# Third graph sum on TensorE and VectorE: the next unit's table entry is read between the products, one wait moves, and the convolution's bias becomes one product

## What was changed

On TensorE the read of the next unit's entry into a register moves from the end of a unit into the 14 products of each visit, behind the eighth; it is now done in every visit, and not once for each unit. TensorE's wait for `added` ahead of the products goes. VectorE's wait for `added` moves from ahead of the addition to ahead of the one-hot. The convolution's bias is one product over three partitions in place of three products over one partition; VectorE prepares its three parts, one to a partition, in ten operations in place of five at the stage's start.

```diff
-            bg3 = sb(ctx, "bg3", [1, 3, D], BF16)
+            bg3 = sb(ctx, "bg3", [3, D], BF16)
+            bgp = sb(ctx, "bgp", [3, 2, D], BF16)
+            third_one = sb(ctx, "third_one", [3, 3], F32)
...
-                sp.dma_start(res[0:1, 0, :], bg.rearrange("(a n) -> a n", a=1)).then_inc(s["bias_in"], 16)
+                sp.dma_start(res[0:3, 0, :], bg.partition_broadcast(3)).then_inc(s["bias_in"], 16)
...
                             wait_alone(pe, s["oh_ready"], v + 1, s["fence_pe"])
-                            wait_alone(pe, s["added"], v + 1, s["fence_pe"])
...
                                         start=(c == 0 and m == 0), stop=(c == Q - 1 and m == 1))
+                                if c == Q // 2 and m == 1:
+                                    load_ahead(ahead_unit, unit(pe, u + 1))
                             last.then_inc(s["mm_done"], 1)
                             pe.reg_mov(at_visit, v + 1)
                         pe.reg_mov(at_unit, u + 1)
-                        load_ahead(ahead_unit, unit(pe, u + 1))
...
-                    for m in range(3):
-                        last = nc.tensor.matmul(pW[:], tri[0:1, 1, :], bg3[0:1, m, :], start=False, stop=(m == 2))
-                    last.then_inc(s["conv"], 1)
+                    nc.tensor.matmul(pW[:], tri[0:3, 1, :], bg3[:], start=False, stop=True).then_inc(s["conv"], 1)
...
                 dve.wait_ge(s["bias_in"], 16)
-                for m in range(3):
-                    own.step(nc.vector.tensor_copy(bg3[0:1, m, :], res[0:1, 0, :]))
+                dve.wait_ge(s["const"], 1)
+                own.step(nc.vector.tensor_copy(bg3[:], res[0:3, 0, :]))
+                own.step(nc.vector.tensor_tensor(res[0:3, 0, :], res[0:3, 0, :], bg3[:], ALU.subtract))
+                own.step(nc.vector.tensor_scalar(bg3[:], bg3[:], third_one[:, 0:1], None, ALU.mult))
+                for m in range(1, 3):
+                    own.step(nc.vector.tensor_copy(bgp[:, 0, :], res[0:3, 0, :]))
                     if m < 2:
-                        own.step(nc.vector.tensor_tensor(res[0:1, 0, :], res[0:1, 0, :], bg3[0:1, m, :], ALU.subtract))
+                        own.step(nc.vector.tensor_tensor(res[0:3, 0, :], res[0:3, 0, :], bgp[:, 0, :], ALU.subtract))
+                    own.step(nc.vector.tensor_scalar(bgp[:, 1, :], bgp[:, 0, :], third_one[:, m:m + 1], None, ALU.mult))
+                    own.step(nc.vector.tensor_tensor(bg3[:], bg3[:], bgp[:, 1, :], ALU.add))
                 dve.sem_inc(s["bg3"], 1)
...
                     wait_alone(dve, s["mm_done"], v + 4, s["fence_dve"])
-                    wait_alone(dve, s["added"], v + 1, s["fence_dve"])
...
+                            wait_alone(dve, s["added"], v + 1, s["fence_dve"])
                             nc.vector.scalar_tensor_tensor(
                                 oh[:, ds(v % 2, 1)].rearrange("p a q n -> p (a q) n"), bc(ids.unsqueeze(1), (P, Q, P)), bases[:, ds(tile, 1)],
                                 bc(dstT[:, ds(u * Q, Q)].unsqueeze(2), (P, Q, P)), ALU.add, ALU.is_equal).then_inc(s["oh_ready"], 1)
...
                     if isinstance(i, int) and i * G + k == NT - 1:
+                        wait_alone(dve, s["added"], v + 1, s["fence_dve"])
                         add_pending(v)
```

More of the change, by code:

```diff
@@ L1653, in _ @@
                 own.step(nc.gpsimd.memset(tri[:], 1.0))
+                own.step(nc.gpsimd.memset(third_one[:], 0.0))
+                own.step(nc.gpsimd.affine_select(out=third_one[:], in_=third_one[:], compare_op=ALU.not_equal, fill=1.0,
+                                                 base=0, pattern=[[-1, 3]], channel_multiplier=1))
                 nc.gpsimd.affine_select(out=tri[:, 0, :], in_=tri[:, 0, :], compare_op=ALU.is_ge, fill=0.0,
@@ L1908, in _ @@
                 dve.wait_ge(s["bias_in"], 16)
-                for m in range(3):
-                    own.step(nc.vector.tensor_copy(bg3[0:1, m, :], res[0:1, 0, :]))
+                dve.wait_ge(s["const"], 1)
[4 more added lines that the diff above has]
+                    own.step(nc.vector.tensor_copy(bgp[:, 0, :], res[0:3, 0, :]))
                     if m < 2:
-                        own.step(nc.vector.tensor_tensor(res[0:1, 0, :], res[0:1, 0, :], bg3[0:1, m, :], ALU.subtract))
+                        own.step(nc.vector.tensor_tensor(res[0:3, 0, :], res[0:3, 0, :], bgp[:, 0, :], ALU.subtract))
+                    own.step(nc.vector.tensor_scalar(bgp[:, 1, :], bgp[:, 0, :], third_one[:, m:m + 1], None, ALU.mult))
+                    own.step(nc.vector.tensor_tensor(bg3[:], bg3[:], bgp[:, 1, :], ALU.add))
                 dve.sem_inc(s["bg3"], 1)
-                dve.wait_ge(s["const"], 1)
                 dve.wait_ge(s["small_in"], 48)
```

## The program it belongs to

```python
# x: 6250 x 512; src, dst: 100000 edges, sorted by dst
x = x + gnn0(layernorm(x), ...)
x = x + ffn0(layernorm(x), ...)
# the stage that is changed (the edges are those of src and dst):
xn = layernorm(x)
agg = segment_sum(xn[src], dst, 6250)
agg = agg / maximum(deg, 1)[:, None]
x = x + (xn + alpha * (agg @ W.T + b))
# and its router, then the last stage:
x = x + switch_ffn(layernorm(x), ...)
```

## The kernel as it stood

| | |
|---|---|
| device time, median of 3 runs | 5542.7 us (5528.2 to 5547.04) |
| the profiled execution: its time, its span | 5545.61 us, 5543.9 us |
| first and last of the 2240 products `pV` | 3833.1 us, 5191.4 us |
| mean granted TensorE clock over the span | 0.759 of full speed |
| TensorE, VectorE, GpSimd busy from 4600 to 4800 us | 136.37, 64.53, 108.19 us of 200 |
| the same stretch: granted clock, share of DMA, GB/s | 0.86, 0.59, 176 |

### One profiled run, no edit

The page is one execution under the profiler, slowest core; times in us unless marked ns, Lnnn a source line. Parts: engine busy times, 40 slices in busy tenths (PEclk is TensorE's granted clock), DMA queues, the critical chain, the costliest instruction groups (busy, mean ns, idle before and its releaser), DMA issues. The chain is left out here.

```text
span 5543.9 us, 57890 instructions
## 1 busy us (share of the span) xinstructions
PE 3080.8 (56%) x16427; PEld 2151.9 (39%) x16428; DVE 1950.6 (35%) x3559; ACT 1046.8 (19%) x1671; POOL 2168.0 (39%) x2185
## 2 busy tenths in 40 slices
PE   8600103553001111118999999994666767666679
PEld 7600003552000000017777777883222323322367
DVE  7400005889201000004444445443223233233256
ACT  2200003550000000002323233331001111111244
POOL 0177771000677777770000000003554555555144
PEclk9955556885555555559999999997888889888789
DMA  2211001120100000002222222224555556555355
GB/s 86 36 9 8 8 5 32 46 76 0 27 3 3 3 7 3 7 7 81 86 94 88 97 82 98 88 97 141 175 172 155 174 175 184 176 176 161 98 187 154
DMA packets 249382, 458.27 MB, mean 83 GB/s; under 512 B 93498, under 2 KB 115114, under 8 KB 249150
## 3 DMA queue, kind: packets, MB, share of 16 engines
q0 software_dynamic: 112384, 235.97, 16.6%
q1 hardware_dynamic: 136766, 219.40, 12.4%
HBM read 388.49 MB, written 73.25 MB: 83 GB/s over the span
## 5 line engine op out<-in xcount | busy, mean ns | idle before, releaser
L1665 POOL DMA_INDIRECT rows<-xn_rows,srcT x784 | 745.5, 951 | 626.0 <-DVEq L1942 375.8
L117 POOL DMA_INDIRECT msg_c<-hid_rows,srcT x784 | 812.6, 1036 | 257.8 <-issue 248.2
L1764 PE MATMUL pV<-rows,oh 128*128 x2240 | 627.1, 436 | 343.5 <-issue 241.3
L1092 PE MATMUL pG<-parts,los 128*128 128x200 bf16 x1920 | 254.1, 288 | 501.3 <-issue 395.6
L117 POOL DMA_INDIRECT msg_b<-hid_rows,srcT x464 | 472.8, 1019 | 150.3 <-issue 147.3
L1764 PEld LDWEIGHTS pV<-rows,oh 128*128 x2240 | 241.2, 108 | 718.5 <-issue 554.6
L1651 POOL IOTA bases<- 128x49 f32 x1 | 0.2, 177 | 1308.8 <-POOLq L336 1308.8
L1327 PE MATMUL acc<-wd,hT 128*128 128x512 f32 x1617 | 433.5, 411 | 130.1 <-issue 127.5
L1302 PE MATMUL pG<-xT,wgu_hi 128*128 128x512 f32 (+1 forms) x1232 | 377.5, 386 | 123.7 <-issue 101.5
L1302 PE MATMUL pU<-xT,wgu_hi 128*128 128x512 f32 (+1 forms) x1232 | 372.6, 382 | 123.5 <-issue 65.1
L1092 PEld LDWEIGHTS pG<-parts,los 128*128 128x128 bf16 x1920 | 199.6, 113 | 550.4 <-issue 422.8
(11 more groups left out here) (361 smaller groups left out, 4654.7 us busy)
## 6 DMA issues: line engine op xcount, KB each, us to landing
wd<-wd_rows SPq DMA_DIRECT2D x154, 512.0 KB
we<-in_L_ffn_expert_w SPq DMA_DIRECT2D x16, 1024.0 KB
msg_c<-hid_rows,srcT POOLq DMA_INDIRECT x784
x_rows<-xr SPq DMA_DIRECT2D x49, 256.0 KB
xn_rows<-pair SPq DMA_DIRECT2D x49, 256.0 KB
rows<-xn_rows,srcT POOLq DMA_INDIRECT x784
res<-x_rows SPq DMA_DIRECT2D x49, 256.0 KB
x_rows<-agg SPq DMA_DIRECT2D x49, 256.0 KB
```

The lines of the kernel that those rows point to most:

```text
L117: nc.gpsimd.indirect_dma_start(msg[:, c, :], None, table, bass.IndirectOffsetOnAxis(ap=srcT[:, c:c + 1], axis=0)).then_inc(landed[u % 2], 16)
L1092: last = nc.tensor.matmul(into, los[:, g % 2, b, k * P:(k + 1) * P], parts[:, j, b].rearrange("p f h -> p (f h)"), start=(b == 0 and j == ...
L1665: nc.gpsimd.indirect_dma_start(rows[:, u % RING, c, :], None, xn2_rows, bass.IndirectOffsetOnAxis(ap=srcT[:, u * Q + c:u * Q + c + 1], axi ...
L1764: last = nc.tensor.matmul(pV[:, ds(to, 1), :].rearrange("p a d -> p (a d)"), oh[:, ds(to, 1), c, :].rearrange("p a d -> p (a d)"), rows[:, ...
```

## On the chip

Change in run time: +0.83%.

The changed kernel took 5587.16 us (median of 9 runs, 5569.91 to 5597.28), the kernel before 5539.84 us (10 runs, 5528.2 to 5547.04): a ratio of 1.0083, 95% interval 1.007 to 1.0096. The profiled execution spans 5586.5 us where before had 5543.9 us. Nearly all of it lies in the third sum: its products start from 3833.1 to 5191.4 us before and from 3836.6 to 5233.5 us after, so the last one starts 42.1 us later.

A forecast was written before the change was run, and what follows sets the result against it. The prediction took the TensorE-VectorE loop to bound the stage. It summed 90 (read) - 40 (stalls) + 15 (bias) + 5 (wait) - 3 (preparing the bias) = 67 us saved, forecasting 5476 us, range 5425 to 5545 us.

The forecast's parts named there:

- What bounds the stage: Third sum: the loop between TensorE and VectorE bounds it; GpSimd waits 365.0 us for ring places that VectorE gives back.
- What stands between two visits: TensorE between visits: much "issue" idle time is the entry's read; 1.50 us with it, no gap in 28 products without.
- What the read's removal from between the units is worth: TensorE between units: read partly covered by products already issued, saving 0.8 us a unit, 90 us of 168 us.
- The stalls inside the products: TensorE's products: the read, now made 160 times, stalls them by an estimated 0.25 us each, costing 40 us.
- The other side: Eighth product: read stops the array nearly 1.5 us in all 160 visits, 240 us against 168; about 5600 us; slower 0.13.
- The bias: Convolution on TensorE: one bias product for three saves 27 us over 49 tiles, of which 15 us counted.
- The waits: TensorE's dropped wait for additions saves 5 us at most; VectorE's moved wait nothing, as it is met by then.
- The start: Stage's start: preparing the bias costs 3 us once.

## Looking back

### Why the prediction was wrong

The measured cause is the read of the unit's entry among TensorE's products. With the read alone moved there the kernel took 5583.1 us, 1.0079 of before; with the whole change but the read at its old place 5538.82 us, 1.0001. Point by point:

- **What bounds the stage.** The prediction said the loop of TensorE and VectorE, with GpSimd waiting for ring places. That held: GpSimd's wait for them went from 365.0 to 429.3 us as the kernel got slower.
- **What stands between two visits.** The prediction took a run of 28 products without a gap for two visits with no read of the table between them, and an idle time of 1.50 us between two later visits for the read. The first was misread: the sequencer's records have a read in that run as well, its load at 4844.73 us. The products were 0.43 us apart there (granted clock 0.57 of full speed from 4842 to 4846 us), so the read was over by 4845.5 us while the last product of its visit started at 4846.84 us, and it cost nothing. Ahead of the next visit there was no read, and yet 1.36 us of idle time (`4852.00 3.19 PE L1764 MATMUL pV<-rows,oh 128*128 x14 [1.36 <-issue]`); two sequencer instructions of 0.69 us stand just before it. In the 1.50 us the read itself took only the first 0.1 us, as it had begun under the last products (load at 4864.23 us, idle from 4865.01 us); by the sequencer's records the rest went to the loop's branches, the waits and the addresses of the next visit, which the read had put off.
- **What the read's removal from between the units is worth.** The prediction counted 0.8 us for each of 112 units, 90 us. Between visits 742.1 us became 651.7 us, 90.4 us less. That the number agrees is in part luck: with the read alone moved behind the eighth product it was 48.9 us less, with the read alone behind the second 78.8 us and behind the twelfth 72.5 us. What each of the other parts did to it is not shown. The spread was another one than 0.8 us a unit, too: the 64 changes of unit with nothing between lost 82 us, 1.3 us each on average, and the 47 visits at a tile's end, where transposes and the convolution stand between, lost none (420.1 and 426.9 us).
- **The stalls inside the products: this step failed.** The prediction put them at 0.25 us for each of 160 visits, 40 us. They were 745.2 - 616.2 = 129 us, 0.81 us each, over three times that; with the read alone moved they were 91.2 us. For most reads 0.25 us was not too low: gaps behind the eighth product that were not over 1 us grew by 0.11 us (0.278 to 0.389). But 24 of the 160 gaps were over 1 us, 73.6 us in all, with 3 us each, and the five gaps that follow grew as well, from 0.294 to 0.346 us on average. The slow reads were in the trace of before: 20 of its 112 reads took over 1.5 us of the sequencer's time, 74.6 us in all. They stood between visits, and the idle times by reason put them under "issue" without telling them from the others. In the changed kernel 26 of 160 did, 102.8 us in all, and now with products behind them.
- **The other side.** The prediction named it as a stop of nearly the whole 1.5 us in all 160 visits, at 5600 us. The direction and the place were right. It is not every read that stops the array so: even with the read behind the second product, where hardly anything is queued, the gaps up to 1 us averaged 0.60 us, and behind the eighth most of the gap's growth came from few long stops (some 65 of its 80 us from the 24 gaps over 1 us).
- **The number of reads.** 160 in place of 112 is the smaller part: with the read behind all 14 products of each visit the kernel took 5550.78 us, 1.0021. The same reads two products earlier gave 1.0068. Why those two products matter so is not shown. It may be that a product behind the read holds back TensorE's signal, and with it VectorE's addition and its next one-hot, while a read behind the last product runs beside VectorE's work. VectorE's waits ahead of the addition, those without a named end included, speak for it in one pair (592.3 us with the read behind the twelfth product, 557.0 us with it behind the last) and against it in another (582.1 us before, 545.1 us in the slower changed kernel), and no run isolated it.
- **The bias.** 15 us were counted. TensorE's busy time for it fell from 38.7 us (142 products recorded) to 18.5 us (48 recorded), but the kernel with waits and bias alone took 1.0001 of before and that with the waits alone 1.001, intervals of 0.9988 to 1.0013 and 0.9998 to 1.0021. The two differ by 5 us, their means by 3 us with a 95% interval of 6 us on either side, so the bias gave nothing that can be told from zero, and 15 us lie beyond that interval. The time between a tile's last product and the next tile's first did not fall (420.1 and 426.9 us); what else ends it was not tried.
- **The waits.** 5 us for TensorE's and nothing for VectorE's: alone they took 1.001 of before, with an interval that holds 1. The one-hot starts 0.57 us behind the addition in plain visits, in place of 0.26 us. TensorE did wait more for one-hots (51.2 us with the waits and the bias alone, 25.0 us before), but its wait for the addition, 53.9 us before, is gone: one took the place of the other.
- **The start.** 3 us were counted for preparing the bias; the first sum product came 3.5 us later. That this is the bias is not shown, as with the read alone moved, and the bias as before, it came 2.8 us later.

With the measured sizes the sum is -90 + 129 + 3.5 = 42 us, as the trace has it; the prediction's was -67 us, and 89 us of the difference of 109 us are the stalls in the products.

Two statements bear on the table reads. The Trainium skill, page "Runtime: NRT & Kernel Launch", section "Instruction fetch mechanics", gives about 200 ns for each register that TENSOR_LOAD fetches. Here the load of one register took longer, a median of 306 ns, and with the five instructions that go with it a clean read took 0.9 us, so the load by itself is a third of what a read costs. The page "TensorE: Matmul & The Clock Gate" of the Trainium skill gives TensorE a queue 64 deep in its table of figures at the top. The traces do not contradict it, and show that depth did not help here: the sequencer issued a product in 0.14 us and the array took one in 0.216 us (0.43 us where the granted clock was at its lower level), so by an estimate from the first two the sequencer is 2 x 0.076 = 0.15 us ahead of the array behind the second product, 0.6 us behind the eighth and 0.9 us behind the twelfth. Against a read of 0.9 us this leaves stops of 0.75, 0.3 and 0 us; the clean gaps grew by 0.31, 0.11 and 0.02 us on average, and the median gaps by 0.61, 0.21 and 0.02 us.

### What to carry to other kernels

In this kernel work for TensorE's sequencer cost least behind the last product of a visit, where nothing is still to be issued that VectorE waits for (1.0021), and more among the products (1.0068 to 1.0093). Before moving it under running products, compare its own length with the lead that the sequencer has at that place, count how often it will run there, and look for its longest instances and not for its median; here 24 of 160 made about half of the time that the products lost. An idle time put down to "issue" is not yet the time of the one instruction group that stands in it: the sequencer's own records say when that group began and ended. Saved products (the bias, 20 us of busy time) need not save time: here nothing could be told from zero.

### What the runs showed of the hardware

TensorE's, VectorE's and SyncE's sequencers have stretches of up to twelve us in which each register, load or branch instruction takes 0.70 us, or 1.4 us from one to the next, in place of 0.05 to 0.3 us. In the third sum of the kernel before, instructions of 0.65 to 0.76 us number 253 on TensorE's sequencer, 116 on VectorE's and 132 on SyncE's, and none among the 408 records of ScalarE's and the 111 of GpSimd's. TensorE's lie mostly in groups about 30 us apart (4153 to 4162, 4181 to 4190, 4209 to 4217, 4245 to 4250 us), and VectorE's are partly in the same ones.

With hardly an exception they come while the gathers move data. Of TensorE's 253 none fell into the 43 stretches of over 3 us in which no packet of a gather moved, though these make 22% of the stage and hold 1672 of the 4914 records of its sequencer; 196 fell into the last 10 us before such a stretch, which make 31% of the stage. In the other seven traces 0 or 1 of 241 to 288 fell into such stretches. That is a coincidence in time: the late products may themselves bring on the pause, as GpSimd then waits for ring places. What slows the sequencers was not tried and stays open.

In the same stretches the signal of a finished product came late: one visit's products ran from 3847.05 to 3850.25 us by the profile's modelled ends, their signal is recorded at 3860.32 us, and VectorE's addition of them began at 3860.90 us. Such waits are what the profile calls "remote" ahead of the addition.
